# A graph-attention kernel: LN1's last two passes moved from ScalarE to VectorE, and VectorE's work of a step in another order

**Trace summary.** The page is one execution under the profiler, slowest core; times in us unless marked ns, Lnnn a source line. Parts: engine busy times, 40 slices in busy tenths (PEclk is TensorE's granted clock), DMA queues, the critical chain, the costliest instruction groups (busy, mean ns, idle before and its releaser), DMA issues.

```text
span 1386.3 us, 26643 instructions
## 1 busy us (share of the span) xinstructions
PE 1259.2 (91%) x7880; PEld 1116.0 (80%) x7880; DVE 1258.3 (91%) x3123; ACT 990.4 (71%) x1758; POOL 552.8 (40%) x541
## 2 busy tenths in 40 slices
PE   1799989998999989999999999998999998999997
PEld 1688878887888878888888888887888878888886
DVE  6899999999999999989998998999889898899877
ACT  3777887778777876776677677776766677666673
POOL 3353334333433343333234333333455344554453
PEclk9899999999999999999999999999999999999999
DMA  6211111011200012000000000000112111111102
GB/s 182 60 33 45 41 33 36 30 53 30 99 9 8 16 30 91 8 15 8 8 8 15 8 8 17 9 9 9 46 39 68 38 38 38 45 58 48 38 31 76
DMA packets 58474, 51.30 MB, mean 37 GB/s; under 512 B 13616, under 2 KB 51376, under 8 KB 58416
## 3 DMA queue, kind: packets, MB, share of 16 engines
q1 hardware_dynamic: 44880, 38.17, 8.9%
q10 hardware_dynamic: 13536, 12.42, 3.3%
HBM read 42.09 MB, written 8.48 MB: 36 GB/s over the span
## 4 chain that ended last, share of the span: by engine, by line
DVE 49%; issue 21%; PE 16%; ACT 10%; DVEq 3%; ACTq 1%; DMA 1%; POOL 0%; SPq 0%
DVE Glo L649 8%; PE F L925 8%; DVE junk L556 6%; DVE r L659 5%; PE U L900 5%; DVE st L638 4%; DVE st L676 4%; DVE t L604 3%; DVE F L670 3%; DVE t L611 2%; DVE ssc L592 2%; DVE r L631 2%; ACT Ghi L481 2%; ACT G L479 2%; ACT Hhi L454 2%
## 5 line engine op out<-in xcount | busy, mean ns | idle before, releaser
L925 PE MATMUL F<-W2hi,Ghi 128*128 128x256 f32 x1536 | 440.7, 287 | 64.6 <-DVE Glo L649 60.7
L479 ACT ACTIVATE G<-U,b1c 128x512 f32<-128x512 f32 x384 | 264.5, 689 | 312.5 <-PE U L900 299.6
L925 PE MATMUL F<-W2hi,Glo 128*128 128x256 f32 x1536 | 429.9, 280 | 0.0
L925 PE MATMUL F<-W2lo,Ghi 128*128 128x256 f32 x1536 | 429.8, 280 | 0.0
L925 PEld LDWEIGHTS F<-W2hi,Ghi 128*128 128x128 f32 x1536 | 290.1, 189 | 103.1 <-DVE Glo L649 69.3
L649 DVE TENSOR_TENSOR Glo<-G,Ghi 128x512 fp32r<-128x512 f32 x288 | 227.5, 790 | 82.3 <-ACT Ghi L481 70.8
L925 PEld LDWEIGHTS F<-W2lo,Ghi 128*128 128x128 f32 x1536 | 290.9, 189 | 11.6
L925 PEld LDWEIGHTS F<-W2hi,Glo 128*128 128x128 f32 x1536 | 291.2, 190 | 0.0
L900 PE MATMUL U<-Hhi,W1hi 128*128 128x512 f32 x768 | 259.5, 419 | 19.6 <-ACT Ghi L481 19.3
L481 ACT ACTIVATE Ghi<-U,b1c 128x512 fp32r<-128x512 f32 x384 | 263.1, 685 | 0.0
L900 PE MATMUL U<-Hhi,W1lo 128*128 128x512 f32 x768 | 240.5, 395 | 0.0
(11 more groups left out here) (67 smaller groups left out, 1814.2 us busy)
## 6 DMA issues: line engine op xcount, KB each, us to landing
xin<-in_x_dram SPq DMA_DIRECT2D x32, 512.0 KB, 3.8
t<-sj_dram ACTq DMA_DIRECT2D x46, 256.0 KB, 3.2
out_dram<-xs SPq DMA_DIRECT2D x15, 512.0 KB, 4.6
adjin<-in_adj_dram SPq DMA_DIRECT2D x16, 256.0 KB, 3.9
W1raw<-in_L_gnn_W_dram SPq DMA_DIRECT2D x3, 1024.0 KB, 8.3
W2raw<-in_L_gnn_W_dram SPq DMA_DIRECT2D x3, 1024.0 KB, 10.8
rows<-in_L_gnn_attn_w_dram SPq DMA_DIRECT2D x3, 256.0 KB, 5.0
rows<-in_L_gnn_g_dram SPq DMA_DIRECT2D x6, 128.0 KB, 4.8
```

The source lines that it names most:

```text
L479: nc.scalar.activation(G[:, c % 2, :], U[:, c % 2, :], ACT.Gelu, bias=b1c[:, l, c:c + 1]).then_inc(gelu_done, 1)
L925: last = nc.tensor.matmul(F[:, p, b, d0:d0 + D], g[:, toks], w[:, c, :], start=(c == 0 and q % PER == 0 and at_ == 0), stop=(c == KH - 1 a ...
```

**Old kernel.**

- median of 3 runs: 1390.94 us (1390.1 to 1391.72)
- profiled execution, its own time: 1388.28 us
- its span: 1386.3 us
- mean granted TensorE clock: 0.984 of full
- TensorE matmul busy: 1259.2 us (91%)
- VectorE busy: 1258.3 us (91%)
- ScalarE busy: 990.4 us (71%)
- GpSimd busy: 552.8 us (40%)
- ScalarE, LN1's normalising pass (L444): 99.5 us, 192 of 593 ns
- VectorE, times g1 (L659) and plus the rest (L661): 92.4 and 103.5 us, 48 of each

**Computes.**

```python
def layer(x, mask, l):                        # x: [64, 128, 256]
    si = x @ attn_w[l, :d]; sj = x @ attn_w[l, d:]
    s = si[:, :, None] + sj[:, None, :] + attn_b[l]
    s = where(s >= 0, s, 0.2 * s)
    attn = softmax(where(mask, s, -inf))
    h = layernorm(x + attn @ x, g1[l], beta1[l])            # LN1
    ff = gelu(h @ W1[l] + b1[l]) @ W2[l] + b2[l]            # 256 -> 1024 -> 256
    return layernorm(h + ff, g2[l], beta2[l])               # LN2

h = relu(layernorm_without_affine(x)); mask = adj + eye > 0
out = x + layer(layer(layer(h, mask, 0), mask, 1), mask, 2)
```

**Patch.** LN1 was finished in two places. ScalarE normalised r (tokens as rows), TensorE transposed it, and ScalarE applied g1 and beta1 to the transposed copy as scale and bias; VectorE applied g1 and (beta1 + b2) to r in chunk 7, for the residual. Now VectorE does all of LN1 in rows, with two operations for each of the four graphs: `centre1`, (r - mean) * g1, in chunk 3, and `finish1`, times rstd plus (beta1 + b2), in chunk 4. What is transposed then holds b2 as well, and `affine_h` takes it off with a bias alone. GpSimd's `rstd1` has two operations instead of four. VectorE's other work of a step is placed anew: the dots are spread over chunks 2, 3 and 4, and LN2's statistics, aggregate, centring and finish are in chunks 4, 5, 5 and 6 instead of 2, 3, 3 and 4.

```diff
@@ -326,14 +323,7 @@
 
             def rstd1(n):
 
-                pool.wait_ge(mv1_done, GPI * (n + 1))
-                after(pool, n1_done, GPI * n)
-                nc.gpsimd.tensor_tensor(ve1[:, :], mv1[:, :, 1], epsc[:, :], ALU.add).then_inc(rs1_steps, 1)
-                nc.gpsimd.tensor_tensor(nm1[:, :], mv1[:, :, 0], mone[:, :], ALU.mult).then_inc(rs1_steps, 1)
-                pool.wait_ge(rs1_steps, 4 * n + 2)
-                nc.gpsimd.tensor_tensor(rs1[:, :], ve1[:, :], mhalf[:, :], ALU.pow).then_inc(rs1_steps, 1)
-                pool.wait_ge(rs1_steps, 4 * n + 3)
-                nc.gpsimd.tensor_tensor(nmr1[:, :], nm1[:, :], rs1[:, :], ALU.mult).then_inc(rs1_steps, 1)
+                rstd(n, mv1, mv1_done, ve1, rs1, rs1_steps)
 
             def w1_lo(l, c0, c1):
 
...
@@ -437,13 +427,6 @@
                 after(act, agg_ready, BANKS * n)
                 nc.scalar.copy(eT[:, :, :], T[:, 1, :].rearrange("p (q j) -> p q j", q=GPI)).then_inc(et_copied, 1)
 
-            def normalise1(n, p):
-
-                act.wait_ge(rs1_steps, 4 * n + 4)
-                for q in range(GPI):
-                    nc.scalar.activation(r[p][:, q, :], r[p][:, q, :], ACT.Identity, bias=nmr1[:, q:q + 1],
-                                         scale=rs1[:, q:q + 1]).then_inc(n1_done, 1)
-
             def affine_h(n, l, p):
 
                 after(act, h_lo, KD * n)
@@ -451,8 +434,7 @@
                 for k in range(KD):
                     act.wait_ge(ht_psum, KD * n + k + 1)
                     for dst in (hT, Hhi[p]):
-                        nc.scalar.activation(dst[:, k, :], T[:, k, :], ACT.Identity, bias=be1c[:, l, k:k + 1],
-                                             scale=g1c[:, l, k:k + 1]).then_inc(h_act, 1)
+                        nc.scalar.activation(dst[:, k, :], T[:, k, :], ACT.Identity, bias=nb2c[:, l, k:k + 1]).then_inc(h_act, 1)
 
 
             def w1_hi_part(l, c0, c1):
...
@@ -509,12 +490,7 @@
                             w2_hi_part(l, 4, 5)
                     if c == 2 and far is not None:
                         exps(far)
-                    if c == 3:
-                        if nxt is not None:
-                            normalise1(nxt, 1 - p)
                     if c == 4:
-                        if last is not None:
-                            store_sj(last, group(l, i, 3))
                         if last_of_layer(l, i):
                             w1_hi_part(l + 1, 2, 5)
                         if first_of_layer(l, i):
@@ -523,7 +499,9 @@
                         if nxt is not None:
                             affine_h(nxt, layer(l, i, 1), 1 - p)
                         if last is not None:
-                            load_sj(last)
+                            store_sj(last, group(l, i, 3))
+                    if c == 6 and last is not None:
+                        load_sj(last)
                     if c == 6 and last_of_layer(l, i):
                         w1_hi_part(l + 1, 5, 7)
                     if c == KH - 1 and last_of_layer(l, i):
...
@@ -653,19 +631,28 @@
             def add_rows(l):
                 nc.vector.tensor_tensor(row(l, CB), row(l, CB), row(l, B2), ALU.add).then_inc(cb_ready, 1)
 
-            def h_rows(n, p, l):
-
-                dve.wait_ge(ht_psum, KD * (n + 1))
-                nc.vector.tensor_tensor(r[p][:, :, :], r[p][:, :, :], row4(l, G1), ALU.mult).then_inc(hres_steps, 1)
-                dve.wait_ge(hres_steps, 2 * n + 1)
-                nc.vector.tensor_tensor(r[p][:, :, :], r[p][:, :, :], row4(l, CB), ALU.add).then_inc(hres_steps, 1)
+            def centre1(n, p, l):
+
+                after(dve, rs1_steps, 2 * n)
+                for q in range(GPI):
+                    dve.wait_ge(mv1_done, GPI * n + q + 1)
+                    nc.vector.scalar_tensor_tensor(out=r[p][:, q, :], in0=r[p][:, q, :], scalar=mv1[:, q, 0:1],
+                                                   in1=row(l, G1), op0=ALU.subtract, op1=ALU.mult).then_inc(c1_done, 1)
+
+            def finish1(n, p, l):
+
+                dve.wait_ge(rs1_steps, 2 * n + 2)
+                for q in range(GPI):
+                    dve.wait_ge(c1_done, GPI * n + q + 1)
+                    nc.vector.scalar_tensor_tensor(out=r[p][:, q, :], in0=r[p][:, q, :], scalar=rs1[:, q:q + 1],
+                                                   in1=row(l, CB), op0=ALU.mult, op1=ALU.add).then_inc(n1_done, 1)
 
             def f_of(p, q):
                 return F[:, p, q // PER, (q % PER) * D:(q % PER + 1) * D]
 
             def residual2(n, p):
 
-                dve.wait_ge(hres_steps, 2 * (n + 1))
+                dve.wait_ge(n1_done, GPI * (n + 1))
                 dve.wait_ge(w2_done, KH * (n + 1))
                 nc.vector.tensor_tensor(F[:, p, :, :], F[:, p, :, :],
                                         r[p][:, :, :].rearrange("p (b q) d -> p b (q d)", q=PER), ALU.add).then_inc(x2_done, 1)
...
@@ -745,21 +740,14 @@
             input_moments(3)
             mask(3)
             scale_mask(3)
-            dve.wait_ge(s_rows, 16 * ROWS)
-            add_rows(0)
-            add_rows(1)
-            dve.wait_ge(cb_ready, 2)
-            h_rows(0, 0, 0)
 
             def body(l, i, p):
                 n, nxt, far, last, prev = at(l, i, 0), at(l, i, 1), at(l, i, 2), at(l, i, 3), at(l, i, -1)
                 feat, new = input_group(l, i, 3), input_group(l, i, 4)
                 for c in range(KH):
-                    if c == 2 and nxt is not None:
-                        dve.wait_ge(bn1, GPI * (nxt + 1))
-                    if c == 3 and prev is not None:
+                    if c == 5 and prev is not None:
                         dve.wait_ge(bn2, GPI * (prev + 1))
-                    if c == 5 and new is not None:
+                    if c == 6 and new is not None:
                         dve.wait_ge(in_bn, GPI * (new + 1))
                     if c not in POOL_CHUNKS:
                         split_g(n, c)
@@ -778,43 +766,53 @@
                             residual2(prev, 1 - p)
                         if nxt is not None:
                             residual(nxt, group(l, i, 1), 1 - p)
+                    if c == 2:
+                        if nxt is not None:
                             statistics1(nxt, 1 - p)
-                    if c == 2:
+                            dve.wait_ge(bn1, GPI * (nxt + 1))
+                        if last is not None:
+                            dots(last, group(l, i, 3), layer(l, i, 3), range(1))
                         if nxt is not None:
                             aggregate1(nxt)
                         if last_of_layer(l, i):
                             w1_lo(l + 1, 0, 2)
+                    if c == 3:
                         if first_of_layer(l, i):
                             w2_lo(l, 4, 5)
+                        if nxt is not None:
+                            centre1(nxt, 1 - p, layer(l, i, 1))
                         if last is not None:
-                            dots(last, group(l, i, 3), layer(l, i, 3))
+                            dots(last, group(l, i, 3), layer(l, i, 3), range(1, 2))
+                    if c == 4:
+                        if l == 1 and isinstance(i, int) and i == ITEMS - 1:
+                            dve.wait_ge(cb_ready, L)
+                        if nxt is not None:
+                            finish1(nxt, 1 - p, layer(l, i, 1))
+                        if last is not None:
+                            dots(last, group(l, i, 3), layer(l, i, 3), range(2, GPI))
                         if prev is not None:
                             statistics2(prev, 1 - p)
-                    if c == 3 and prev is not None:
-                        aggregate2(prev)
-                        centre2(prev, group(l, i, -1), 1 - p, layer(l, i, -1))
-                    if c == 4:
+                    if c == 5:
                         if prev is not None:
-                            finish2(prev, group(l, i, -1), layer(l, i, -1))
+                            aggregate2(prev)
+                            centre2(prev, group(l, i, -1), 1 - p, layer(l, i, -1))
                         if new is not None:
                             statistics0(new)
-                    if c == 5:
-                        if new is not None:
-                            aggregate0(new)
-                            mask(new)
                         if last_of_layer(l, i):
                             w1_lo(l + 1, 2, 5)
                         if first_of_layer(l, i):
                             w2_lo(l, 5, KH)
-                    if c == 6 and new is not None:
-                        scale_mask(new)
+                    if c == 6:
+                        if new is not None:
+                            aggregate0(new)
+                            mask(new)
+                        if prev is not None:
+                            finish2(prev, group(l, i, -1), layer(l, i, -1))
                     if c == KH - 1:
```

(44 more changed lines are left out.)

**Outcome.** The kernel now needs 7.8% more time.

The changed kernel took 1498.92 us (median of 4 runs, 1497.72 to 1500.01), the kernel before 1390.52 us (1389.37 to 1391.72, 4 runs beside it): the ratio is 1.078, 95% interval 1.076 to 1.080. It is 108 us slower.

What follows compares the result with a forecast made beforehand. TensorE and VectorE were both taken as 91% busy; late h and Hlo lengthen a 27.0 us step to about 29.3, adding about 89 us less a few for overlaps: 1472 us, between 1430 and 1506.

Steps and rivals of the forecast that it cites:

- h is ready too late for TensorE's transposes: TensorE's transposes of h: h ready at about 728.5 where they ran at 727.35, so they come 1.2 us later.
- The step that carried this: VectorE behind gelu 3, still ending at 723.27: split 3 0.65, centre1 1.65, dots 0.7, split 4 0.65, finish1 1.65 us.
- The sum: Whole kernel: 31 x 2.2 us in the later two layers plus 14 x 1.5 us in the first, about 89 us.
- Hlo held back: GpSimd: Hlo behind LN2's rstd, aggregate ending about 732.4 instead of 725.9; Hlo complete near 737.2, wanted at about 735.
- VectorE's load: VectorE: hardly moves; two passes over 128x1024 go, eight of 128x256 come, 1.66 us for four.

**Why the prediction was right.**

**What was forecast and what came.** Forecast were 1472 us, between 1430 and 1506, slower with a chance of 0.89. Measured were 1498.9 us against 1390.5 us before, a ratio of 1.078 (1.076 to 1.080).

**The main cause is that h is ready too late for TensorE's transposes.** In the changed kernel TensorE waits 106.2 us there, in 47 of 48 steps, against 7.0 us in one step before; the 60.7 us of waits for VectorE's Glo that it had before are gone. When only LN1 was moved ahead within VectorE's order (centring before the fourth chunk's Glo, finishing right behind it), with the same work on every engine, the waits at the transposes fell to 7.0 us and the kernel took 1431.4 us, 67.5 us less. That is about three fifths of the loss, although waits for Hlo rose by 39.7 us to 48.3.

**The step that carried this was right.** It was that ScalarE's fourth gelu still ends when it did, because the exponentials before it stay, and that the VectorE chain behind it (Glo, centring, one graph's dots, Glo, finishing) takes longer than TensorE has until the transposes. The forecast was 5.2 us for the chain and transposes 1.2 us later; the trace shows a chain of 5.1 us, and transposes that start 5.2 us behind that gelu where they started 3.9 us behind it, so 1.3 us later. TensorE's idle time ahead of them was 2.15 us in the step shown, more than this 1.3, since it no longer waits for Glo earlier in the step.

**The sum: right in the later layers, too small in the first and at the end.** The forecast was 2.2 us more for each of 31 steps of the second and third layers, 1.5 us for 14 of the first, 89 us in all, less a few for overlaps. In the profiled executions the 31 steps took 68.8 us more, 2.2 each. The 16 of the first layer took 36.3 us more and not 21, with 7.0 of them in the first step, and the stretch behind the last transposes, which the sum left out, took 5.9 us more. Together with the few us taken off for overlaps, that is about the 27 us between forecast and result.

**Hlo held back: right in kind, too large in size.** The forecast said that LN2's aggregate would end 9.1 us behind that gelu (it was 9.0), that GpSimd's unchanged order would put Hlo behind LN2's rstd, and that the two delays together would cost 2.2 us a step, so about 1 us beside the lateness of h. With Hlo computed ahead of that rstd and nothing else changed, the kernel took 1474.3 us, so this term is 24.6 us, some 0.5 us a step. Most of it lies in the third layer (17.7 us in the profiled executions, 1.2 us a step), where it came out as forecast; in the first it was 2.9 us. With h early as well, the same edit was worth 16.3 us (1431.4 to 1415.1 us): it took the waits for Hlo from 48.3 us to 2.2, but the waits for VectorE's Glo rose by 14.5 us and the matmul time by 13.3. With both mended 24.8 us of loss are left (1415.1 against 1390.2 us), for which the forecast had no term. That the later layers' 2.2 us came out is therefore in part luck: an Hlo term of about half its forecast size, and beside it the clock and what is left.

**TensorE's clock was left out.** Its busy time rose by 35.6 us for the same 7880 matmuls, at a mean granted clock of 0.959 against 0.984. In one step 2.15 us of idle time was followed by a granted clock of 0.60 over 4.2 us, and the stretch from the transposes to chunk 7 took 5.27 us where the next step, at full clock, took 3.70. The whole step was only 0.9 us longer for it (29.9 against 29.0 us in the mean of the second layer), and in the third layer not 0.1 us (31.04 and 30.96). By these differences, and 0.7 us for each of nine steps in the first layer, the falls cost some 14 us of the 108, an estimate (9 times 0.7, 8 times 0.9, 6 times 0.1); no run set them apart. With LN1 early the busy time fell back to 1267.1 us and the clock of the profiled execution rose to 0.993. By the Trainium skill ("TensorE: Matmul & The Clock Gate", What's actually happening) a gate halves TensorE's clock according to how busy it has been; the trace agrees as far as it shows two levels and a fall behind idle time, but a second idle stretch of 2.14 us brought no fall.

**VectorE's load was not the cause.** The forecast said that its load would hardly move. Its busy time rose by 74 us, which looks like a reason. But with LN1 early it was just as busy (1330.2 us) and the kernel 67.5 us faster, and with LN1 on VectorE and all else in the old order it was the least busy of all (1216.9 us) and the kernel took 1550.8 us.

**Neither half of the change is good alone.** The new order alone, with LN1 on ScalarE as before, took 1601.5 us; LN1 on VectorE alone, in the old order, 1550.8 us; both together 1498.9 us. With the new order alone, ScalarE waited 108.2 us to normalise, with the next gelu behind it, and TensorE 69.9 us for GpSimd's Glo. The new order does help the moved LN1, by 52 us, because it takes the dots and LN2's work from ahead of it, but not enough. Of the 24.8 us that are left between the kernel with both repairs and the kernel before, most lie in the first layer (17.0 us in the profiled executions), and the second layer is 1.2 us faster than before. TensorE's waits for GpSimd's Glo are longer (35.2 us against 0.7), but all its waits together hardly are (124.3 against 119.6 us); its matmul time is, by 21.2 us. The cause of this rest stays open.

**What to carry to other kernels.**

Before work is moved to another engine, follow the path from the last input to the first reader within that engine's program order. Here VectorE's busy time barely mattered: with equal work, moving LN1's eight short operations ahead within one engine's order, four of them across a wait for another engine, was worth 67.5 us. And when operations are put later, look at who waits for them on the other engines: an in-order queue that holds one late result (GpSimd's rstd ahead of Hlo, ScalarE's normalising ahead of gelu) passes the delay to work that doesn't need it. A sum of waits is a hint and not a price: 46.1 us of waits for Hlo were taken away for 16.3 us of time, because the next wait took their place, and a step at a lower clock can take as long as one at the full clock, as in the third layer here.

**What the runs showed of the hardware that was not expected.**

VectorE's instructions with two SBUF tensors as inputs take longer beside GpSimd's subtractions of 128x512. `finish2` (four of 128x256, xs and a row) took 1.66 us in the kernel before and 3.84 us in the changed step shown above, where GpSimd's Hlo ran from 821.80 to 824.79 and a Glo from 825.03. These are its rows over the whole run, of the kernel before and of the changed one, and of the score sums (t and the mask) likewise (busy us, mean ns):

```profile
L695 DVE SCALAR_TENSOR_TENSOR xs<-xs,rs,rows 128x256 f32 x128 | 53.4, 481 | 0.0
L604 DVE SCALAR_TENSOR_TENSOR t<-t,ssc,masked 128x128 f32<-128x128 f32 x184 | 71.5, 460 | 8.2 <-DVE ssc L592 7.7
```

```profile
L582 DVE SCALAR_TENSOR_TENSOR t<-t,ssc,masked 128x128 f32<-128x128 f32 x184 | 128.1, 782 | 9.9 <-DVE ssc L570 7.7 <-DMA t<-sj_dram 1.7
L682 DVE SCALAR_TENSOR_TENSOR xs<-xs,rs,rows 128x256 f32 x128 | 97.2, 817 | 0.0
```

Together they are more than VectorE's extra busy time: `finish2` took 63 us more over both of its groups and the score sums 57 us, while LN1's own work on VectorE shrank from 196 to 160 us. The old `h_rows` seems to have been slowed likewise, with 1.93 us for the pass times g1 over 128x1024 that took 1.21 us in the kernel with the new order alone, where it came at another time. With Hlo ahead of the rstd this group of `finish2` took 521 ns in the mean. The passes that read F from PSUM (`centre2`) stayed at 477 or 478 ns in every kernel. The Trainium skill ("GPSIMD Engine Reference", Key points) says that GpSimd contends with VectorE instructions that have two SBUF inputs; these rows agree.

Which engine pays goes by which began first. Of the 188 instructions of `finish2` in the changed kernel 61 took 1.49 to 1.61 us, and 127 took 0.47 or 0.48. Of the 61, 57 began while an Hlo or Glo part of GpSimd ran, and the other four at most 34 ns before a Glo. In the kernel before 39 overlapped an Hlo part too, but had begun first: they took 0.48 us, and the 33 Hlo parts that began under them took 1.89 us in the mean, where the median of all parts was 1.30. So in these traces the one that begins second is the slower one, VectorE's or GpSimd's. What this did to the time was not measured by itself; with LN1 early VectorE was as busy and the kernel 67.5 us faster.
